# Layer 0 experts: the weight of each token and expert through DRAM and a spreading load, in place of a matmul per expert and group

**Profile.** How to read it: one execution, slowest core, us unless ns; L and a number is a source line. 1 busy time by engine, 2 the same in 40 slices (tenths; PEclk the granted TensorE clock), 3 DMA queues, 4 the chain that set the end, 5 groups by cost and what they waited for, 6 DMA issues and landing times. The chain is left out here.

```text
span 1375.5 us, 23479 instructions
## 1 busy us (share of the span) xinstructions
PE 1140.3 (83%) x8582; PEld 547.0 (40%) x8582; DVE 1055.7 (77%) x1702; ACT 888.5 (65%) x1621; POOL 467.9 (34%) x626
## 2 busy tenths in 40 slices
PE   3475599999664999999998999989999896869990
PEld 3343256666440233333332332323323232658880
DVE  4586855766488999998898988999988982667763
ACT  3342344444360898898787887878978785758870
POOL 2211225545550122320403302224022074276663
PEclk9796789999885899999999999999999998889995
DMA  4993100000065132230101100102000011668855
GB/s 154 409 408 142 47 0 1 0 0 0 8 225 189 40 117 96 91 117 32 26 25 34 55 25 25 35 18 83 25 3 2 2 46 66 230 241 288 273 170 184
DMA packets 51100, 135.12 MB, mean 98 GB/s; under 512 B 9946, under 2 KB 16242, under 8 KB 46896
## 3 DMA queue, kind: packets, MB, share of 16 engines
q1 hardware_dynamic: 34912, 81.11, 17.2%
q10 hardware_dynamic: 10064, 39.85, 7.3%
q0 software_dynamic: 6016, 12.74, 2.6%
HBM read 62.87 MB, written 72.25 MB: 98 GB/s over the span
## 5 line engine op out<-in xcount | busy, mean ns | idle before, releaser
L1730 DVE TENSOR_REDUCE halfmax<-p_m 128x2 f32<-128x1024 f32 x512 | 601.0, 1219 | 53.3 <-PE p_m L1562 47.9
L1715 ACT ACTIVATE prob<-p_s 128x512 f32<-128x512 f32 x1024 | 551.9, 595 | 115.8 <-PE p_s L1578 95.5
L1589 PE MATMUL p_out<-prob,Vs 128*32 128x256 f32 x4096 | 336.1, 401 | 23.9 <-ACT xn L1678 16.1
L1562 PE MATMUL p_m<-K,Q 48*128 48x512 bf16 x1024 | 210.4, 408 | 47.6 <-DVE halfmax L1730 31.4
L1578 PE MATMUL p_s<-Q,K 51*128 51x512 bf16 x1024 | 214.8, 391 | 1.3 <-DMA Q<-mrows 1.0
L1589 PEld LDWEIGHTS p_out<-prob,Vs 128*32 128x32 f32 x4096 | 82.3, 109 | 204.8 <-issue 120.0
L1562 PEld LDWEIGHTS p_m<-K,Q 48*128 48x128 bf16 x1024 | 49.8, 93 | 252.4 <-issue 141.9
L869 POOL TENSOR_TENSOR mid_parts<-hT,mid_parts 128x512 fp32r<-128x512 f32 x64 | 82.8, 1294 | 107.3 <-ACT mid_parts L794 106.8
L2029 POOL DMA_INDIRECT results<-scaled,index x92 | 96.4, 1048 | 52.3 <-DVE scaled L2069 28.4
L807 ACT ACTIVATE xn<-p_g 128x512 f32<-128x512 f32 x64 | 38.2, 597 | 101.5 <-PE p_u L752 101.5
L1578 PEld LDWEIGHTS p_s<-Q,K 51*128 51x128 bf16 x1024 | 84.2, 95 | 42.1 <-ACT prob L1715 21.3
(11 more groups left out here) (416 smaller groups left out, 1813.1 us busy)
## 6 DMA issues: line engine op xcount, KB each, us to landing
slot_rows<-fill ACTq DMA_DIRECT2D x1, 33800.0 KB, 89.0
w_ring<-packed_weights SPq DMA_DIRECT2D x23, 1026.5 KB, 5.4
got<-slot_rows SPq DMA_DIRECT2D x23, 520.0 KB, 5.9
packed_weights<-parcel SPq DMA_DIRECT2D x8, 1024.0 KB, 5.0
Q<-q_parts SPq DMA_DIRECT2D x64, 96.0 KB
K<-k_parts SPq DMA_DIRECT2D x64, 96.0 KB
parcel<-in_L_ffn_W SPq DMA_DIRECT2D x16, 256.0 KB, 5.4
q_parts<-part SPq DMA_DIRECT2D x4, 768.0 KB, 4.9
```

What stands on the lines that cost most here:

```text
L1562: last = nc.tensor.matmul(pair_of(("top", u, n))[:, par * GN:(par + 1) * GN], Q[rows_of, q, pair, at:at + P], K[rows_of, q, pair, kh * GN: ...
L1589: last = nc.tensor.matmul(p_out[32 * h:32 * h + 32, part * HQ:(part + 1) * HQ], Vs[:, quad(u) % 2, kt, h, :], prob[:, kt % 2, h, part * HQ ...
L1715: nc.scalar.activation(prob[:, kt % 2, h, :], score_tile(4 * kt + h)[:, :], ACT.Exp).then_inc(s_exp, 1)
L1730: nc.vector.tensor_reduce(halfmax[:, u % 2, n, :], pair_of(("top", u, n))[:, :].rearrange("p (a s) -> p a s", a=2), AX_X, ALU.max).then_in ...
```

**Starting point.**

| | us |
|---|---|
| median of three runs | 1378.95 |
| profiled execution: its own time | 1377.28 |
| profiled execution: its span | 1375.5 |
| busy in the span: PE / DVE / ACT / POOL | 1140.3 / 1055.7 / 888.5 / 467.9 |
| the 64 matmuls `p_w`: first and last start | 180.9, 353.3 |
| 226 to 247 us (the experts of layer 0), busy: PE / DVE / ACT / POOL | 21.00 / 13.23 / 9.40 / 10.63 |
| 226 to 247 us: granted TensorE clock, DMA share | 1.00, 0.00 |
| 172 to 182 us (the end of the gating): PE busy, clock | 7.53, 0.67 |

**Reference program.**

```python
primary_mask = jnp.zeros((E,), bool).at[top_i[:, :S].reshape(-1)].set(True)
sim = jnp.where(primary_mask[None, :], similarity_matrix, -jnp.inf)
expert_map = jnp.where(~primary_mask & (best_sim >= THRESHOLD), best_j, ids)
rerouted = expert_map[top_i]
...
g, u = jnp.split(jnp.einsum('nh,efh->enf', x, gate_up_proj), 2, axis=-1)
hmid = jax.nn.silu(g) * u
y = jnp.einsum('enf,ehf->enh', hmid, down_proj)
out = jnp.einsum('ne,enh->nh', combine, y)
```

**Patch.**

`WT` (now only `wT`, float32, 8 rows) is multiplied by the 8 x 8 map `column` in the gating phase: eight more matmuls and eight more copies out of PSUM, one after the other over the one buffer `p_lT[0]`. The result is stored to DRAM (`final_weights`, 8 x 4096 float32) ahead of the end of that block. In the experts' phase SyncE loads, for each group, 8 x 512 of these weights onto all 128 partitions (2 MB in SBUF, two buffers); the load of the next group waits until DVE has used the last weights of the group before. The matmul `p_w` and its operands are gone, and DVE multiplies by `spread` from SBUF.

```diff
@@ phase_gating
-        parts = tmp("parts", [P, T, 2 * E])
-        own = tmp("own", [2 * E, E])
+        wT, moved = tmp("wT", [E, N]), tmp("moved", [E, N])
...
+                sp.wait_ge(s_moved, 2 * G)
+                sp.dma_start(final, moved[:]).then_inc(s_stored, 16)
+                sp.wait_ge(s_stored, 16)
...
-                    nc.scalar.activation(WT[:, g * GN:(g + 1) * GN], p_w[g % 2][0:2 * E, :], ACT.Copy).then_inc(s_wTs, 1)
+                    nc.scalar.activation(wT[:, g * GN:(g + 1) * GN], p_w[g % 2][0:E, :], ACT.Copy).then_inc(s_wTs, 1)
+                for g in range(G):
+                    act.wait_ge(s_moved, 2 * g + 1)
+                    nc.scalar.activation(moved[:, g * GN:(g + 1) * GN], p_lT[0][0:E, :], ACT.Copy).then_inc(s_moved, 1)
...
+                pe.wait_ge(s_parts, 2)
+                for g in range(G):
+                    pe.wait_ge(s_wTs, g + 1)
+                    wait_pos(pe, s_moved, 2 * g)
+                    nc.tensor.matmul(p_lT[0][0:E, :], column[:], wT[:, g * GN:(g + 1) * GN], start=True, stop=True).then_inc(s_moved, 1)
...
-                high = parts[:, :, 0:E].bitcast(F32R)
-                nc.vector.tensor_copy(high, wts[:]).then_inc(s_parts, 1)
-                dve.wait_ge(s_parts, 1)
-                nc.vector.tensor_tensor(parts[:, :, E:2 * E], wts[:], high, ALU.subtract).then_inc(s_parts, 1)
...
-                chain.link(nc.vector.tensor_copy(pick[:], column[:].unsqueeze(2).broadcast_to([2 * E, E, P])))
@@ split_input
-    k.nc.vector.tensor_scalar(w_rows, WT[:, ds(g * GN, GN)], 1.0, None, ALU.mult).then_inc(s_x, 1)
@@ phase_experts0
-        w_rows = tmp("w0_rows", [2 * E, 2, GN], F32R)
+        spread = tmp("w0_spread", [P, 2, E, GN])
...
+            @block.sync
+            def _(sp):
+                def load(g, c):
+                    src = final[:, ds(g * GN, GN)].unsqueeze(0).broadcast_to([P, E, GN])
+                    sp.dma_start(spread[:, c % 2], src).then_inc(s_spread[c % 2], 16)
+
+                def step(base, c, last):
+                    g = base * BG + c
+                    if not last:
+                        wait_pos(sp, s_t, g * E)
+                        load(g + 1, c + 1)
+
+                load(0, 0)
+                by_groups(sp, step)
...
-                    nc.tensor.matmul(p_w[e % 2][:, :], pick[:, e, :], w_rows[:, c % 2, :], start=True, stop=True)
...
-                        nc.vector.tensor_tensor(gate_s[:, e % 2, :], gate_s[:, e % 2, :], p_w[e % 2][:, :], ALU.mult).then_inc(s_t, 1)
+                        if e == 0:
+                            dve.wait_ge(s_spread[c % 2], 16 * (base + c // 2 + 1))
+                        nc.vector.tensor_tensor(gate_s[:, e % 2, :], gate_s[:, e % 2, :], spread[:, c % 2, e, :], ALU.mult).then_inc(s_t, 1)
```

More of the change, by code:

```diff
@@ L579, in top_two, with phase_gating @@
     chain.link(nc.vector.tensor_tensor(values[:], values[:], r[:].unsqueeze(1).broadcast_to([P, 2, tiles]), ALU.mult))
-def phase_gating(k, WT, pick, w_name, guard, loads, splits):
+def phase_gating(k, final, w_name, guard, loads, splits):
     nc, ins = k.nc, k.ins
@@ L591, in phase_gating @@
     s_high, s_low, s_parts, s_wT, s_wTs, s_lT, s_lTs = k.sems(tag + "b", "high low parts wT wTs lT lTs")
+    s_moved, s_stored = k.sem(tag + "_moved"), k.sem(tag + "_stored")
     with ExitStack() as ph:
@@ L610, in phase_gating @@
         route = tmp("route", [P, E, E])
-        chosen, column = tmp("chosen", [2 * E, E, E]), tmp("column", [2 * E, E])
+        chosen, column = tmp("chosen", [E, E, E]), tmp("column", [E, E])
         mine.append((sim[:], bass.AP(ins["L0_ffn_similarity_matrix"].tensor, 0, [[0, P], [E, E], [1, E]])))
@@ L663, in _ @@
                         last.then_inc(s_logit, 1)
-                pe.wait_ge(s_parts, 2)
+                pe.wait_ge(s_parts, 1)
                 for g in range(G):
@@ L667, in _ @@
                     for t in range(GT):
-                        last = nc.tensor.transpose(p_w[g % 2][0:2 * E, t * P:(t + 1) * P], parts[:, g * GT + t, :], k.ident[:])
+                        last = nc.tensor.transpose(p_w[g % 2][0:E, t * P:(t + 1) * P], wts[:, g * GT + t, :], k.ident[:])
                     last.then_inc(s_wT, 1)
@@ L688, in _ @@
                         nc.vector.tensor_copy(logitT[:, g % 2, :], p_lT[g % 2][0:E, :]).then_inc(s_lTs, 1)
-                chain.link(nc.vector.tensor_tensor(own[:], k.ident[0:2 * E, 0:E], k.ident[0:2 * E, E:2 * E], ALU.add))
                 dve.wait_ge(s_logit, G)
@@ L700, in _ @@
                 chain.link(nc.vector.tensor_tensor(wts[:], masks[:, 1], wide(values[:, 1, :]), ALU.mult))
-                chain.link(nc.vector.tensor_tensor(wts[:], wts[:], cand[:], ALU.add))
-                high = parts[:, :, 0:E].bitcast(F32R)
-                nc.vector.tensor_copy(high, wts[:]).then_inc(s_parts, 1)
-                dve.wait_ge(s_parts, 1)
-                nc.vector.tensor_tensor(parts[:, :, E:2 * E], wts[:], high, ALU.subtract).then_inc(s_parts, 1)
+                nc.vector.tensor_tensor(wts[:], wts[:], cand[:], ALU.add).then_inc(s_parts, 1)
                 nc.vector.tensor_reduce(used[:], masks[:, 0].rearrange("p t e -> p e t"), AX_X, ALU.max).then_inc(s_prim, 1)
@@ L731, in _ @@
                 chain.link(nc.vector.tensor_tensor(route[:], route[:], k.eye8[:], ALU.add))
-                chain.link(nc.vector.tensor_tensor(chosen[:], route[0:2 * E], own[:].unsqueeze(2).broadcast_to([2 * E, E, E]), ALU.mult))
-                chain.link(nc.vector.tensor_reduce(column[:], chosen[:].rearrange("p i j -> p j i"), AX_X, ALU.add))
-                chain.link(nc.vector.tensor_copy(pick[:], column[:].unsqueeze(2).broadcast_to([2 * E, E, P])))
+                own = k.ident[0:E, 0:E].unsqueeze(2).broadcast_to([E, E, E])
+                chain.link(nc.vector.tensor_tensor(chosen[:], route[0:E], own, ALU.mult))
+                nc.vector.tensor_reduce(column[:], chosen[:].rearrange("p i j -> p j i"), AX_X, ALU.add).then_inc(s_parts, 1)
 def by_groups(eng, step):
@@ L752, in product3, with split_input @@
     return nc.tensor.matmul(out, ll, rh, start=False, stop=stop)
-def split_input(k, WT, dve, s_x, x, w_rows, g):
+def split_input(k, dve, s_x, x, g):
     h = k.HT[:, ds(g * GN, GN)]
@@ L759, in split_input, with phase_experts0 @@
     dve.wait_ge(s_x, 2 * g + 1)
-    k.nc.vector.tensor_tensor(x[:, 1, :], h, x[:, 0, :], ALU.subtract)
-    k.nc.vector.tensor_scalar(w_rows, WT[:, ds(g * GN, GN)], 1.0, None, ALU.mult).then_inc(s_x, 1)
-def phase_experts0(k, WT, pick, w_gu, w_down):
+    k.nc.vector.tensor_tensor(x[:, 1, :], h, x[:, 0, :], ALU.subtract).then_inc(s_x, 1)
+def phase_experts0(k, final, w_gu, w_down):
     nc = k.nc
@@ L771, in phase_experts0 @@
         "x0", "chain x gu silu t mid high low y yT turn gated res")
+    s_spread = k.sems("x0_spread", "0 1")
     LAG = 3
@@ L776, in phase_experts0 @@
         x = tmp("x0_parts", [P, 2, 2, GN], F32R)
-        w_rows = tmp("w0_rows", [2 * E, 2, GN], F32R)
+        spread = tmp("w0_spread", [P, 2, E, GN])
         gate_s, mid, yT = k.xn, k.hT, k.gated[:, 1].rearrange("p t d -> p (t d)")
         mid_parts = tmp("mid_parts", [P, 4, 2, GN], F32R)
-        p_g, p_u, p_w = psum(nc, ph, "p_g", 2), psum(nc, ph, "p_u", 2), psum(nc, ph, "p_w0", 2)
+        p_g, p_u = psum(nc, ph, "p_g", 2), psum(nc, ph, "p_u", 2)
         p_y, p_t = psum(nc, ph, "p_y0", 1)[0], psum(nc, ph, "p_t0", 1)[0]
@@ L916, in step @@
                         if e == 5 and not last:
-                            split_input(k, WT, dve, s_x, x[:, (c + 1) % 2], w_rows[:, (c + 1) % 2, :], g + 1)
-                split_input(k, WT, dve, s_x, x[:, 0], w_rows[:, 0, :], 0)
+                            split_input(k, dve, s_x, x[:, (c + 1) % 2], g + 1)
+                split_input(k, dve, s_x, x[:, 0], 0)
                 by_groups(dve, step)
@@ L2120, in build @@
         packed = nc.dram_tensor("packed_weights", [E, P, WP], F32).ap()
+        final = nc.dram_tensor("final_weights", [E, N], F32).ap()
         results = nc.dram_tensor("results", [2 * N, D], F32).ap()
@@ L2138, in build @@
             with ExitStack() as mixture:
-                WT, pick = tensor(mixture, "WT", [2 * E, N], F32R), tensor(mixture, "pick", [2 * E, E, P], F32R)
                 w_gu = [tensor(mixture, f"w_gu_{n}", [P, E, 2 * P], F32R) for n in ("high", "low")]
@@ L2146, in build @@
                     pieces += [(down[:], w_down[0][:], w_down[1][:], s_w0, 32)]
-                    phase_gating(k, WT, pick, "L0_ffn_gate_wT", (ALU.max, 1e-12),
+                    phase_gating(k, final, "L0_ffn_gate_wT", (ALU.max, 1e-12),
                                  [(gu[:], ins["L0_ffn_gu"], s_w0), (down[:], ins["L0_ffn_down"], s_w0)], pieces)
-                phase_experts0(k, WT, pick, w_gu, w_down)
+                phase_experts0(k, final, w_gu, w_down)
             part = tensor(attn, "part", [P, PART_SLOTS, 2, 3, S], BF16)
```

**After the run.** New time over old: 1.009, so slower.

The kernel after takes 1392.56 us (median of six runs, 1390.16 to 1394.92) against 1380.04 us (median of six, 1378.04 to 1381.58): a ratio of 1.009, 95% interval 1.0076 to 1.0104. It is slower by about 12.5 us.

The account below looks back on a forecast made before the run. TensorE, always busy at clock 1.00, was taken to set the pace in the experts' phase. 40 us freed less 6 of stall gave 34; less 21 added, net 13 us faster: 1366 us, 1355 to 1379 in 8 of 10 cases.

Parts of the forecast that it names:

- What the matmul p_w costs: Experts' phase, TensorE: removing p_w frees 0.62 us per expert, 2.69 becoming about 2.07; 64 of them give 40 us.
- What VectorE takes back of it: Experts' phase: VectorE will not follow the whole TensorE gain; 0.8 us of stall per group, 6 us.
- The bursts of VectorE's own work: Experts' phase: about 13 of 16.5 us per group, bursts at experts 5 and 7; stall taken as 0.8 us per group.
- The eight rounds of matmul and copy in the gating: Gating: eight serial rounds of matmul (1.02) and copy (0.55) with signals, 1.9 us each, 15 us added on the path.
- Store and first load: Before the first multiplication: store and wait 2.5 us; first 2 MB load 9 us, at most 10.8, where VectorE started after 5.7.
- the slow clock after the wait: Start of the experts' phase: TensorE comes back from idle at a lower clock, 1 us added.
- Later loads hidden: Experts' phase: the loads after the first have 16 us each and stay hidden, adding nothing.
- The rival that the forecast named: Experts' phase: 128 partitions reading the same 16 KB slow loads over 20 us, bounding groups; 1397 us; slower by over 0.3%: 0.12.

**Why the prediction was wrong.**

It forecast 1366 us, 13 us faster, as a gain of 34 us in the experts' phase less a start that is 21 us longer. Measured were 12.5 us slower. The main cause has two parts. The first multiplication by the tokens' weights now comes 31.4 us later in the chain (eight rounds of matmul and copy 18.5, store 3.9, first load 9.0), 10 us more than forecast. And of the 40 us of TensorE time that the removed matmul freed only 14.7 us were gained, 19 us less than forecast, for the most part because VectorE's multiplication by the weights now has both inputs in SBUF, and it and GpSimd's instructions hold each other up.

- **What the matmul p_w costs: right.** The forecast read 0.62 us per expert and group from the distances between matmul starts, though p_w itself shows 0.50 us. Afterwards experts follow every 2.04 to 2.07 us where they were 2.69 apart. The Trainium skill, "TensorEngine Tiling (Array Packing)", Key Properties, says that a change of tiling mode drains TensorE. The trace shows longer steps on both sides of the 16-row matmul, 0.32 to 0.42 us where they are 0.23 without it, and they went with it. Whether a matmul of 16 rows among those of 128 is such a change no run shows, and none took the 16 rows alone away.
- **What VectorE takes back of it: the step that failed.** The forecast allowed 0.8 us of stall of TensorE per group, 6 us in all; 25 us came. It was counted from VectorE's own work at 0.69 us per multiplication, whatever its inputs. That the inputs' place in memory changes was not weighed. With two SBUF inputs the multiplication took 914 ns in the mean and up to 1.79 us, and GpSimd's addition of 1.30 us took 1.72; before, with one input in PSUM, it took 686 ns in the mean and never over 690, though 15 of the 64 started well inside an instruction of GpSimd. With the silu written to PSUM, so that one input is there, the multiplication took 689 ns, two groups 36.5 us in place of 40.8, and the kernel 1375.8 us. The same edit on kernels without any store, load or extra round took them from 1359.1 to 1344.3 us. Between first and last multiplication the two edits gave 14.4 and 15.0 us, so this costs 14 to 15 us. The second pair has no load at all in the experts' phase, so the loads are not its cause.

  In the Trainium skill, "SBUF — State Buffer", Who interferes with whom, a VectorE instruction with two SBUF inputs contends with a GpSimd instruction that reads SBUF; by its section Summary: rules for kernel authors, the second one to issue "fully blocks" until the first finishes. The trace agrees but for the first 0.14 us of the second one's work: the multiplication that started 0.39 us into GpSimd's instruction ended 0.55 us after it, where a whole one takes 0.69, and GpSimd's, started 0.47 us before the end of one of VectorE's, went from 1.30 to 1.62. With the rows of before a multiplication could have been priced to wait up to one GpSimd instruction of 1.29 us; the waits seen are 1.1 us at expert 6, 0.3 at expert 7 and 0.4 to 0.9 at expert 0 of most groups.
- **The bursts of VectorE's own work: too small.** With the silu in PSUM, where the multiplication is not held up, a group takes 18.0 to 18.5 us against 16.9 at TensorE's own pace (8 x 2.05 and 0.44 for the turning of the output), so 1.1 to 1.6 us of stall and not 0.8; a subtraction of GpSimd's stretched to 1.61 us is still in it. With constant weights in SBUF (no rounds, store or loads) and the silu in PSUM the time from first to last multiplication fell by 31.4 us, where the forecast had 34.
- **The eight rounds of matmul and copy in the gating: right in kind, too small.** Forecast 15 us, measured 18.5; with the eight rounds left out the first multiplication came 19.9 us sooner and the kernel took 1373.8 us. The first two rounds took 1.8 us each, near the 1.9 forecast. From the third on the matmul took 1.86 in place of 1.02 us, and a round 2.63: TensorE's granted clock is 0.50 (1.2 of 2.4 GHz) in the window from 182 to 192 us. Ahead of the fall TensorE had worked without a pause at its transposes up to 174.8 us and then, between the rounds, waited 0.77 us after each 1.02 of work. Six rounds at 0.84 us more are 5 us; the forecast priced all eight at the fast level, a little too high (1.9 where 1.8 was measured), and the first overlaps the last copy.
- **Store and first load: too small.** Forecast 2.5 us for the store with its wait, measured 4.15 to the start of the next phase (0.3 before). Forecast 9 us for the first load, "10.8 at most" by twice a 1 MB load; it took 14.6. That bound was false: it carried over the rate of a load with long runs from distinct addresses. The same 2 MB took 7.1 us in runs of 16 KB and 8.5 us from distinct addresses in runs of 2 KB; why only short runs from one small source are slow is open. For the slow clock after the wait the forecast had 1 us. The first group of experts took 19.4 us, with a granted clock of 0.50 from 213 to 216 us and 0.68 from 216 to 220; in a kernel without rounds, store and loads it took 17.7, at 1.00 throughout. The difference is 1.6 us.
- **Later loads hidden: right.** The forecast had them inside a group's time. Two groups took 40.8 us with the loads, and 40.8 us in a kernel without any.
- **The rival that the forecast named, a load over 20 us that bounds every group,** did not come about: the loads took 14.6 us, under the 20 us of a group. The kernel ended on that side by other ways. The rival's 1397 us is also less than its own terms give: 176 us for the groups in place of 172, and a start longer by 21 us, make about 1404.
- **The sum with the measured terms** is 31.4 - 14.7 = 16.7 us slower. In the profiled pair, 15.0 us apart, 1.7 us came back elsewhere, part of it in stretches that the change leaves alone; by the medians the difference is 12.5 us.

It took both parts to make the kernel slower: with the eight rounds left out it was 0.34% faster than before (0.9966, interval 0.9952 to 0.9979), with one input of the multiplication in PSUM 0.15% (0.9985, interval 0.9973 to 0.9998).

**What to carry to other kernels.**

When an operand of a VectorE instruction moves from PSUM to SBUF, count its inputs: with two in SBUF it has to be laid against GpSimd's instructions in time, and the duration that it had before no longer gives its price. When work leaves the loop for the stretch ahead of it, add the latencies of that stretch link by link, small serial matmuls at the slow clock too: here 18.5 + 3.9 + 9.0 us, paid once, outweighed the 14.7 us that came of 64 matmuls fewer in the loop. And price a load by one of the same run length and the same kind of source, not by bytes.

**What the runs showed of the hardware.**

- Waiting for the other engine shows as duration, not as idle time: the multiplication of 128x512 by the weights from SBUF lasts 0.69 or up to 1.79 us for the same work, and no wait for GpSimd is noted beside the long ones.
- A load of 2 MB onto 128 partitions took 14.6 us in 2 KB runs from one 16 KB source, 7.1 us from such a source in 16 KB runs, and 8.5 us in 2 KB runs from 2 MB of distinct addresses.
- All 19 multiplications from two SBUF inputs that started inside an instruction of GpSimd and lasted over 0.75 us ended 0.55 us after it; with one input in PSUM the multiplications took 0.67 to 0.69 us, those inside GpSimd's instructions too.
- Removing one matmul of 16 rows of 0.50 us from between matmuls of 128 rows shortened the sequence by 0.62 us.
